# Token loop of a fused attention and expert kernel: maxima, variance and divisions in another order

### What does this kernel compute?

```python
h = tokens_of(image)                                    # 64 images, 64 patches + class token, HID = 128
h = concatenate([h, relu(conv(embedding(text)))], 1)    # 65 + 128 = 193 tokens
h = h + attention(layernorm(h))                         # 8 heads, point distances in the logits, softmax
h = h + experts64(layernorm(h))                         # top 2 of 64 experts, capacity 256, and a shared expert
h = h + state_space(layernorm(h))                       # scan over the tokens, gelu, gate
h = h + experts8(layernorm(h))                          # top 2 of 8, silu(gate) * up, down
```

### What does the change do?

The same instructions are issued in another order. On VectorE: the row sums of the attention's output stay at step 6, and the seven small operations that make the variance of them move behind the maxima of step 7; the text's convolution moves from step 1 to step 0; the slot positions are read in step 3 and no longer in step 4; the divisions of the heads move from step 5 (behind its maxima) to step 4. On ScalarE the copy of the weighted values comes after the exponentials. On TensorE the output projection comes before the last sum of squares. The end of the loop is split in the same way.

```diff
@@ -904,10 +904,10 @@
                         add_squares(f, h - 2)
                     if h == 5 and back:
                         heads_normed(q, pb)
+                    if h == 6 and back:
+                        attention_out(q, pb)
                     if h == 6 and front:
                         add_squares(f, 3)
-                    if h == 6 and back:
-                        attention_out(q, pb)
                     if h == 7 and ahead:
                         tokens(r + 2)
                     if h == 7 and front:
@@ -1029,20 +1029,20 @@
                 f, q, s = r + 1, r - 1, r - 2
                 for h in range(8):
                     turned(r, h)
-                    if h == 0 and back:
-                        heads(q, 3, osb2[1 - p])
                     if h == 0 and routing:
                         normed2(s)
                     if h == 0 and ahead:
                         conv(r + 2)
-                    if h in (2, 4, 6):
-                        heads(r, h // 2 - 1, osb2[p])
                     if 2 <= h < 5 and front:
                         squares(f, h - 2)
                     if h < 7:
                         probs(r, h + 1)
                     elif front:
                         probs(f, 0)
+                    if h == 0 and back:
+                        heads(q, 3, osb2[1 - p])
+                    if h in (2, 4, 6):
+                        heads(r, h // 2 - 1, osb2[p])
                     if h == 0 and routing:
                         router(s)
                     if h == 1 and routing:
@@ -1093,11 +1093,12 @@
                 if not isinstance(sent, int) or sent >= 1:
                     dve.wait_ge(scattered, SENT * sent)
 
-            def variance(step, x, st, mv):
-
+            def row_sums(step, x, st):
                 for j in range(TILES):
                     ins = V.bn_stats(st[:, j, :], x[:, j, :])
                 step(ins)
+
+            def variance(step, st, mv):
                 V.tensor_tensor(mv[:, :, 0], st[:, :, 1], st[:, :, 4], ALU.add)
                 step(V.tensor_tensor(mv[:, :, 1], st[:, :, 1], st[:, :, 4], ALU.subtract))
                 V.tensor_scalar(mv[:, :, 0], mv[:, :, 0], 0.5, None, ALU.mult)
@@ -1105,7 +1106,6 @@
                                             op0=ALU.mult, op1=ALU.mult))
                 step(V.tensor_tensor(mv[:, :, 1], mv[:, :, 1], st[:, :, 2], ALU.add))
                 step(V.tensor_tensor(mv[:, :, 1], mv[:, :, 1], st[:, :, 5], ALU.add))
-
 
             def one_hot(f):
                 dve.wait_ge(y_loaded, 16 * f + 16)
@@ -1126,7 +1126,8 @@
             def statistics(step, f):
 
                 dve.wait_ge(h_sb_ready, f + 1)
-                variance(step, h_sb, st, mv)
+                row_sums(step, h_sb, st)
+                variance(step, st, mv)
                 step(V.tensor_scalar(vv[:, :], mv[:, :, 1], (1.0 + EPS) / HID, EPS * EPS, ALU.mult, ALU.add),
                      var_ready, f + 1)
 
@@ -1159,8 +1160,11 @@
                 step(V.tensor_tensor(flat(h1), m.hres[:, bass.ds(q - 1, 1), :, :].rearrange("p a j c -> p (a j c)"),
                                      pb[0:ROWS, 1, :], ALU.add), h1_ready, q + 1)
 
+            def row_sums2(step):
+                row_sums(step, h1, st2)
+
             def statistics2(step, q):
-                variance(step, h1, st2, mv2)
+                variance(step, st2, mv2)
                 step(V.tensor_scalar(vv2[:, :], mv2[:, :, 1], 1.0 / HID, EPS, ALU.mult, ALU.add), var2_ready, q + 1)
 
             def normed2(q, xf, scattered, sent):
@@ -1216,7 +1220,7 @@
                 step(V.tensor_tensor(m.hres[:, bass.ds(s - 1, 1), :, :].rearrange("p a j c -> p (a j c)"), flat(h1),
                                      pb[0:ROWS, 0, :], ALU.add), hres_ready, s + 1)
 
-            def slots(step, s, sli, scattered, sent):
+            def positions(step, s):
                 dve.wait_ge(pos_mm, s + 1)
                 pos = pb[0:ROWS, 1, 0:TILES * E1].rearrange("p (j e) -> p j e", j=TILES)
                 V.tensor_copy(m.carry[:, :], pb[0:1, 1, TILES * E1:TILES * E1 + E1])
@@ -1224,6 +1228,8 @@
                                      cview(m, "eoff1", ROWS)[:, None, :].broadcast_to([ROWS, TILES, E1]), ALU.add))
                 step(V.scalar_tensor_tensor(out=apb[:, :, :], in0=pos, scalar=float(CAP), in1=ap_[:, :, :],
                                             op0=ALU.is_lt, op1=ALU.mult), pos_read, s + 1)
+
+            def slots(step, s, sli, scattered, sent):
                 step(V.tensor_tensor(ohk[:, :, :, :], ohk[:, :, :, :],
                                      apb[:, None, :, :].broadcast_to([ROWS, 2, TILES, E1]), ALU.mult))
                 step(V.tensor_reduce(slf[:, :], ohk[:, :, :, :].rearrange("p k j e -> p (k j) e"), AX_X, ALU.add))
@@ -1252,7 +1258,7 @@
                         maxima(f, 0)
                     if h == 0 and front:
                         statistics(front_step, f)
-                    if h == 1 and ahead:
+                    if h == 0 and ahead:
                         text(r + 2)
                     if h == 1 and front:
                         normed(f)
@@ -1262,14 +1268,17 @@
                         chosen(routing_step, s)
                     if h == 3 and routing:
                         shared_out(routing_step, s)
+                        positions(routing_step, s)
                     if h == 4 and routing:
                         slots(routing_step, s, sli2[p], scattered[p], sent)
-                    if h == 5 and back:
+                    if h == 4 and back:
                         heads_normed(back_step, q, pb)
                     if h == 5 and routing:
                         weights(routing_step, s)
                     if h == 6 and back:
                         residual(back_step, q, pb)
+                        row_sums2(back_step)
+                    if h == 7 and back:
                         statistics2(back_step, q)
                 assert not front or front_step.n == STEPS_F, front_step.n
                 assert not back or back_step.n == STEPS_B, back_step.n
@@ -1295,7 +1304,9 @@
             chosen(step, last - 1)
             shared_out(step, last - 1)
             residual(back_step, last, at)
+            row_sums2(back_step)
             statistics2(back_step, last)
+            positions(step, last - 1)
             slots(step, last - 1, sli2[(last - 1) % 2], scattered[(last - 1) % 2], (last - 2) // 2)
             normed2(last, xf2[last % 2], scattered[last % 2], (last - 1) // 2)
             weights(step, last - 1)
@@ -1303,6 +1314,7 @@
             best(step, last)
             chosen(step, last)
             hidden(step, last)
+            positions(step, last)
             slots(step, last, sli2[last % 2], scattered[last % 2], (last - 1) // 2)
             shared_out(step, last)
             weights(step, last)
```

### What does the profiler show before the change?

How to read it: one execution, slowest core, us unless ns; L and a number is a source line. 1 busy time by engine, 2 the same in 40 slices (tenths; PEclk the granted TensorE clock), 3 DMA queues, 4 the chain that set the end, 5 groups by cost and what they waited for, 6 DMA issues and landing times. The chain is left out here.

```text
span 2827.3 us, 45841 instructions
## 1 busy us (share of the span) xinstructions
PE 2530.5 (90%) x14510; PEld 1654.2 (59%) x14510; DVE 1839.7 (65%) x5279; ACT 1241.7 (44%) x2948; POOL 1598.3 (57%) x1004
## 2 busy tenths in 40 slices
PE   7968999898999999999939069999999999999998
PEld 6754666666666666666626045665555555555565
DVE  1312676667666666666534268888888888888852
ACT  0005766666666666666504023333333333333332
POOL 0000255555555555555660687777788777777721
PEclk9987999999999999999759579999999999999999
DMA  7830000000000000000019122221222222222210
GB/s 277 358 114 4 7 17 17 15 16 15 13 11 12 11 9 8 8 8 4 5 43 318 16 62 64 63 61 50 56 63 62 61 63 63 63 63 63 63 52 31
DMA packets 175098, 163.26 MB, mean 58 GB/s; under 512 B 114486, under 2 KB 162439, under 8 KB 167482
## 3 DMA queue, kind: packets, MB, share of 16 engines
q1 hardware_dynamic: 49826, 115.06, 11.5%
q0 software_dynamic: 114688, 23.11, 5.9%
q10 hardware_dynamic: 10520, 24.27, 2.2%
HBM read 128.46 MB, written 36.28 MB: 58 GB/s over the span
## 5 line engine op out<-in xcount | busy, mean ns | idle before, releaser
L672 POOL DMA_INDIRECT scratch_buf<-xf,slot_i x256 | 559.2, 2184 | 82.1 <-issue 74.6
L1596 POOL DMA_INDIRECT s_gathered<-scratch_y,s_slots x256 | 565.1, 2207 | 54.0 <-issue 50.4
L1817 ACT ACTIVATE s_silu<-s_gate_ps 128x388 f32<-128x388 f32 x512 | 252.7, 494 | 670.7 <-PE s_gate_ps L1718 668.4
L1144 DVE TENSOR_REDUCE minus_maxima<-scores 97x4 f32<-97x772 f32 x256 | 246.0, 961 | 305.1 <-PE scores L769 297.6
L1986 DVE TENSOR_TENSOR s_hidden<-s_silu,s_up_ps 128x388 f32<-128x388 f32 x512 | 286.1, 563 | 221.5 <-PE s_up_ps L1723 207.9
L1718 PE MATMUL s_gate_ps<-s_xgT,tok 128*128 128x388 f32 x1024 | 427.8, 499 | 0.6
L1723 PE MATMUL s_up_ps<-s_x_expert,tok 128*128 128x388 f32 x1024 | 418.7, 491 | 10.2 <-POOL s_x_expert L1605 10.2
L1731 PE MATMUL s_moe_ps<-s_hidden,wd 128*128 128x388 f32 x1024 | 417.9, 490 | 0.0
L995 ACT ACTIVATE probs_rows<-scores,minus_maxima 97x193 f32<-97x193 f32 x1024 | 349.5, 438 | 46.0 <-DVE minus_maxima L1144 46.0
L1002 ACT ACTIVATE probs<-scores 97x776 f32<-97x776 f32 x256 | 209.2, 817 | 316.0 <-PE scores L782 315.1
L1605 POOL TENSOR_TENSOR s_x_expert<-s_xgT,s_w_all 128x388 f32<-128x388 f32 x256 | 260.9, 1020 | 81.8 <-PE s_up_ps L1723 54.0
(11 more groups left out here) (333 smaller groups left out, 3859.2 us busy)
## 6 DMA issues: line engine op xcount, KB each, us to landing
s_w_all<-scratch_buf SPq DMA_DIRECT2D x32, 1552.0 KB, 6.2
patches<-in_xpat SPq DMA_DIRECT2D x14, 2432.0 KB, 9.5
scratch_buf<-zrow ACTq DMA_DIRECT2D x8, 1024.0 KB, 32.4
x_rows<-scratch_buf SPq DMA_DIRECT2D x16, 512.0 KB, 5.3
scratch_y<-x_out ACTq DMA_DIRECT2D x16, 512.0 KB, 6.7
patches<-in_xpat ACTq DMA_DIRECT2D x2, 2432.0 KB, 16.3
scratch_buf<-xf,slot_i POOLq DMA_INDIRECT x256, 5.2
x_w<-in_w SPq DMA_DIRECT2D x16, 256.0 KB, 6.3
```

Source lines behind the costliest of these rows:

```text
L672: nc.gpsimd.indirect_dma_start(out=d["buf1"], out_offset=bass.IndirectOffsetOnAxis(ap=sli[:, n:n + 1], axis=0), in_=xf[:, n % TILES, :], i ...
L1596: nc.gpsimd.indirect_dma_start(out=ga2[p][:, n, :], out_offset=None, in_=d["y1"], in_offset=bass.IndirectOffsetOnAxis(ap=sl2[p][:, n:n + 1 ...
L1817: A.activation(sg[k % 2][:, :], g_ps[k % 2][:, 0:COLS], ACT.Silu).then_inc(sg_ready, 1)
```

### What were the times without the change?

| | before |
|---|---|
| device time, median of 3 runs | 2809.15 us (2805.18 to 2813.93) |
| profiled execution | 2829.16 us, span 2827.3 us |
| TensorE matmul busy | 2530.5 us, 90% |
| VectorE busy | 1839.7 us, 65% |
| ScalarE busy | 1241.7 us, 44% |
| GpSimd busy | 1598.3 us, 57% |
| granted TensorE clock, mean | 0.929 |

### What did the forecast say?

TensorE was taken to set the token loop's pace, busy 34 to 36 of each 38 us. The time before, less 46 us of waits and 8 us for the clock, gave 2755 us, range 2710 to 2798.

### Faster or slower?

The edit cost 1.0% of the run time.

The kernel became slower: 2838.59 us (median, 2826.59 to 2846.56) against 2805.78 us before (2799.56 to 2828.47) in the same comparison, a ratio of 1.010 with a 95% interval of 1.0078 to 1.0122. The rise is clear of the noise, but where only 2% counts as faster or slower it is "the same". The profiled execution of the changed kernel took 2838.43 us, at a mean granted clock of 0.905 against 0.929.

The account below looks back on a forecast made before the run.

Parts of the forecast that it names:

- The three waits that were to go: TensorE's token-loop waits for exponentials, divided heads and normalised tokens: 61 us over 30 passes, three quarters (46 us) expected saved.
- the moved convolution would bring the normalised tokens earlier: On VectorE, the text convolution moves into idle time, bringing the normalised tokens earlier; TensorE's wait was 13.8 us in 900.
- Some wait will be exposed: At the router's normalised rows, ready no sooner, some TensorE wait returns; hence only 46 of 61 us counted.
- The clock, a gain of 8 us: A denser TensorE may end the lower clock from 750 us on, or spread it earlier; 8 us gain of 32.
- The strongest way to the other side: Later variance delays router rows 0.96 us, wait moved not saved, dip in 14 more passes, +28 us, 2837 us; slower 0.05.
- the dip of the clock: From about 750 us, passes run at clock 0.91 and take 38 us, against 1.00 and 36 before; 32 us altogether.
- That the variance ahead of the maxima is what makes the wait for the exponentials: Small variance operations, 1.24 us on VectorE ahead of the first maxima, cause TensorE's exponentials wait, 20.3 us in 900.

### Why was the prediction wrong?

The prediction was 2755 us with a range of 2710 to 2798 us, and 0.89 for faster; the kernel took 2838.6 us, 1.0% more than before. The sum was the time before, less 46 us, which is three quarters of the 61 us that TensorE spent in three waits (the last quarter was to come back as another wait), and less 8 us for a better clock. Two steps failed: the wait that came back, for the router's rows, was far larger, and the clock fell more often and not less.

**The main cause** is the move of the small variance operations behind the maxima of step 7. With everything else of the change kept and only this put back, the kernel took 2736.4 us, 2.9% faster than before; with only this changed, it took 2852.9 us, 1.5% slower than before. The move makes the reciprocal root of the variance later, and then VectorE normalises the router's rows exactly while GpSimd adds the residual. The rows take 2.05 us where they took 1.11, TensorE waits 1.3 us a pass for them, and soon after that wait its clock falls to the lower level: 17 of the 22 falls from 400 to 1300 us came within 2.4 us after TensorE began on the rows. With GpSimd's addition held until the rows were done, the rows took 1.1 us again and the changed kernel 2788.6 us, 50 us less; the same hold brought the kernel with only the variance moved from 2852.9 to 2818.2 us, against 2815.9 before, where no difference is left. With the wait left as it was but filled with matmuls that nobody reads, it took 2779.2 us, 59 us less, and most passes ran at the full clock. The two overlap and are not to be added.

**The three waits that were to go, 61 us over the loop: right for two.** These are TensorE's waits for the exponentials, for the divided heads and for the normalised tokens. None is left for the first two, 35.4 us in 900 before. That the moved convolution would bring the normalised tokens earlier did not come out: their wait fell from 13.8 to 10.7 us only because it came 7 times and not 10, and when the clock was kept up by filling the rows' wait it was 1.5 us in every pass, 38.1 us in 900.

**"Some wait will be exposed", a quarter of the gain: this term failed.** That the router's rows become ready no sooner was seen; but TensorE's wait for them was 31.5 us in the same 900 us, four fifths of the 38.5 us by which the three waits fell. At the full clock a pass took 35.95 us before, 33.2 us with the variance put back and 34.5 us in the changed kernel, so the moved variance gave back 1.3 of 2.75 us, about half and not a quarter. The step that was missed is that not only the order on VectorE moves, but the time at which two engines meet: the prediction left the duration of the row operations out, as if they kept the 1.11 us that they took before, away from GpSimd's addition. The Trainium skill, page SBUF — State Buffer, section "Who interferes with whom", says that VectorE and GpSimd share one pair of ports to the working memory, that a tensor_scalar in a mode that uses both ports contends for it with GpSimd, and that the one that comes second is blocked until the first ends. The trace agrees: GpSimd's addition began 0.1 us ahead of the rows and kept its 1.28 us; it ended at 909.84 us, the first of the four row operations took 1.26 us and so ended at 909.92, and the other three took 0.33 us each, where all four had taken 0.34 before.

**The clock, a gain of 8 us: wrong in sign.** Passes 3 to 30 had a mean clock of 0.90 against 0.94 in the trace of before. What the saved waits bring is seen at the full clock alone, 34.5 us a pass against 35.95, and the falls of the clock take it back: the mean pass was 36.9 us, against 37.0 before. Taken as mean less full-clock pass over 28 passes, the falls cost some 67 us and before some 29 us, an estimate from these rows: a loss of some 38 us where a gain of 8 was forecast. The Trainium skill, page TensorE: Matmul & The Clock Gate, section "HAM oscillation — how this bites in real kernels", describes a loop that loses the clock in each turn because TensorE waits once in each. The trace agrees as to the loop: TensorE waits 1.3 us for the rows once in each pass, and 23 of passes 3 to 30 have a stretch at the lower clock.

**The strongest way to the other side, at 2837 us, met the time within 2 us, in part by luck.** It had the router's rows later by one of the maxima, 0.96 us, no wait saved, and the dip of the clock in 14 more passes. The rows did come later and the dip did spread. But two waits were saved, the rows also took 0.9 us longer beside GpSimd, which it did not have, and the first two passes took 15 us longer. To the kernel getting slower the prediction gave 0.05, and 0.06 to the same, which is what a rise of 1.0% counts as where the bound is 2%.

**That the variance ahead of the maxima is what makes the wait for the exponentials: half right.** With the variance put back there and the other moves kept, that wait was 9.2 us in 900 and not 20.3 as before. The other moves had already removed more than half of it; which of them did, the output projection ahead of the last sum of squares or another, was not tried. The move of the variance had little left to win there and the rows to lose.

**The first two passes were not considered.** They took 90.4 us at a clock of 0.60 against 75.0 us at 0.84, and they did so (87 to 92 us) in every kernel with the other moves, and did not (74 us) in the two with the variance alone. So 13 to 17 us of the loss would come from the other moves, before the steady loop begins. This is one trace of each, and the kernel before with three matmuls that nobody reads added in each pass took 82.4 us there without any of the moves, so it is not shown. Which of them it would be was not tried.

Open: why a wait of 1.3 us for the rows brings the fall in most passes, while a wait of 1.5 us for the normalised tokens brings it in six of 28 passes when the rows' wait is filled with matmuls, and in 19 of 28 when GpSimd's addition is held and the rows' wait is 0.4 us.

### What carries over to other kernels?

When work moves on one engine, ask for every instruction behind it what will then run beside it on the other engines, and cost it by its time in such company: here the same row operations took 1.11 us apart from GpSimd's addition and 2.05 us beside it. A wait on TensorE costs more than its length where the clock falls after it, so count passes at the full clock and passes with a fall apart. And undo each part of a bundle by itself: here five moves together were worth 2.9% and the sixth cost 3.9 points.

### What did the runs show of the hardware that was not expected?

- Filling a wait with useless matmuls made the kernel 59 us faster: four 128 x 128 matmuls, 1.08 us a pass, kept the granted clock at 1.00 in 22 of 28 passes.
- GpSimd's addition does not slow when it meets VectorE's row operations (1.25 to 1.28 us either way); VectorE alone pays, 2.05 us against 1.11. GpSimd began first in every meeting, by 0.01 to 0.14 us, so the other order is not shown.
- The normalised tokens meet GpSimd too, where it issues the sending of rows. With the variance put back their four operations took 2.14 us in the median; with only the variance moved they began in the 0.3 us between two such issues and took 1.10 us.
